# Two gated FFN layers: the second product is started inside the first, six of its eight output chunks at a time

## The edit

Both FFNs now call one function, ffn_core. The second product is cut in two. Its output chunks 0 to 5 (B1, banks 0 to 5) are computed hidden chunk by hidden chunk between the chunks of the first product, which runs two chunks ahead and uses banks 6 and 7. Chunks 6 and 7 (B2) follow in a second pass over all 32 hidden chunks, in banks 0 and 1, which are evacuated before it. That pass loads all 8 groups of W2 once more, whole. The gates of all four token tiles are spread before the loop, into GBF. HB has its dependencies by hidden chunk instead of as a whole. The diff of the first FFN (the second is changed alike):

```diff
+        GBF = self.sb("GBF0", [128, T], BF16, es)
         for tt in range(NTT):
             col = tt * 512
-            for hg in range(NC):
-                w1b = W1B[hg % 2]
-                tw = em.dma("gpsimd", ... w1d[g] ..., after=w1b.wdeps())
-                for hq in range(4):
-                    hc = hg * 4 + hq
-                    Ph = self.P[hc % 2]
-                    (8 matmuls into Ph, then the activation into HB)
+            Pg = self.P[2]
             bg = em.op("tensor", lambda e, c=col: e.matmul(
                 Pg.ap[:], self.OB1.ap[:], GRB.ap[0:1, c:c + 512], start=True, stop=True), ...)
-            bg2 = em.op("vector", lambda e: e.tensor_copy(GB.ap[:], Pg.ap[:]), ...)
-            for hg in range(NC):
-                w2b = W2B[hg % 2]
-                tw = em.dma("gpsimd", ... w2d[g] ..., after=w2b.wdeps())
-                for hq in range(4):
-                    for oc in range(NC):
-                        (one matmul into self.P[oc])
-            for oc in range(NC):
-                (two vector operations: P[oc] to XR[oc])
+            bg2 = em.op("vector", lambda e, c=col: e.tensor_copy(
+                GBF.ap[:, c:c + 512], Pg.ap[:]), ...)
+
+        self.ffn_core("f0", w1d, w2d, 8, 40, AF.Gelu_apprx_tanh, HB, W1B, W2B, GBF, evac0)
+
+    def ffn_core(self, tag, w1d, w2d, b1_off, b2_off, act, HB, W1B, W2B, GBF, evac):
+        HBc = [Buf(HB.ap[:, h * 512:(h + 1) * 512]) for h in range(FC)]
+        for tt in range(NTT):
+            def emit_A(hc):
+                hg, hq = hc // 4, hc % 4
+                w1b = W1B[hg % 2]
+                if hq == 0:
+                    tw = em.dma("gpsimd", ... w1d[g] ..., after=w1b.wdeps())
+                Ph = self.P[6 + hc % 2]
+                (8 matmuls into Ph, then the activation into HBc[hc])
+            def emit_B1(hc):
+                w2b = W2B[hg % 2]
+                if hq == 0:
+                    tw = em.dma("gpsimd", ... w2d[g] ..., after=w2b.wdeps())
+                for oc in range(6):
+                    P = self.P[oc]
+                    (one matmul)
+            def emit_B2(hc):
+                w2b = W2B[hg % 2]
+                if hq == 0:
+                    tw = em.dma("gpsimd", ... w2d[g] ..., after=w2b.wdeps())
+                for oi, oc in enumerate((6, 7)):
+                    P = self.P[oi]
+                    (one matmul)
+            emit_A(0)
+            emit_A(1)
+            for hc in range(FC):
+                if hc + 2 < FC:
+                    emit_A(hc + 2)
+                emit_B1(hc)
+            for oc in (0, 1):
+                evac(oc, tt, self.P[oc], GBF)
+            for hc in range(FC):
+                emit_B2(hc)
+            for oc in (2, 3, 4, 5):
+                evac(oc, tt, self.P[oc], GBF)
+            for oi, oc in enumerate((6, 7)):
+                evac(oc, tt, self.P[oi], GBF)
```

More of the change, by code:

```diff
@@ L737, in l0_ffn @@
         GROW.read(g3); GRB.wrote(g3)
-        Pg = self.P[2]
+        GBF = self.sb("GBF0", [128, T], BF16, es)
         for tt in range(NTT):
             col = tt * 512
-            for hg in range(NC):
-                w1b = W1B[hg % 2]
-                tw = em.dma("gpsimd", lambda e, g=hg, b=w1b: e.dma_start(
-                    out=b.ap[:], in_=w1d[g]), after=w1b.wdeps())
-                w1b.wrote(tw)
-                for hq in range(4):
-                    hc = hg * 4 + hq
-                    Ph = self.P[hc % 2]
[L750 to L764, removed]
+            Pg = self.P[2]
             bg = em.op("tensor", lambda e, c=col: e.matmul(
@@ L768, in l0_ffn @@
             GRB.read(bg); Pg.wrote(bg)
-            bg2 = em.op("vector", lambda e: e.tensor_copy(GB.ap[:], Pg.ap[:]),
-                        after=Pg.rdeps() + GB.wdeps())
-            Pg.read(bg2); GB.wrote(bg2)
-            for hg in range(NC):
-                w2b = W2B[hg % 2]
-                tw = em.dma("gpsimd", lambda e, g=hg, b=w2b: e.dma_start(
-                    out=b.ap[:], in_=w2d[g]), after=w2b.wdeps())
-                w2b.wrote(tw)
-                for hq in range(4):
-                    hc = hg * 4 + hq
-                    for oc in range(NC):
[L780 to L789, removed]
@@ L790, in l0_ffn @@
-            for oc in range(NC):
[L791 to L802, removed]
+            bg2 = em.op("vector", lambda e, c=col: e.tensor_copy(
+                GBF.ap[:, c:c + 512], Pg.ap[:]), after=Pg.rdeps() + GBF.wdeps())
@@ new lines, in l0_ffn, with evac0 @@
+            Pg.read(bg2); GBF.wrote(bg2)
+        def evac0(oc, tt, P, GBFb):
+            col = tt * 512
+            tmp = TMP[oc % 2]
+            e1 = em.op("vector", lambda e, Pp=P, o=oc, t=tmp, c=col: e.scalar_tensor_tensor(
+                t.ap[:], Pp.ap[:], self.CP.ap[:, 40 + o:41 + o], GBFb.ap[:, c:c + 512],
+                ALU.add, ALU.mult),
+                after=P.rdeps() + GBFb.rdeps() + tmp.wdeps() + self.CP.rdeps())
+            P.read(e1); GBFb.read(e1); tmp.wrote(e1)
+            e2 = em.op("vector", lambda e, o=oc, t=tmp, c=col: e.scalar_tensor_tensor(
+                self.XR[o].ap[:, c:c + 512], self.XR[o].ap[:, c:c + 512], 2.0,
+                t.ap[:], ALU.mult, ALU.add),
+                after=[e1] + self.XR[oc].wdeps())
+            tmp.read(e2); self.XR[oc].wrote(e2)
@@ L803, in l0_ffn @@
+        self.ffn_core("f0", w1d, w2d, 8, 40, AF.Gelu_apprx_tanh, HB, W1B, W2B, GBF, evac0)
         em.barrier()
         es.close()
+    def ffn_core(self, tag, w1d, w2d, b1_off, b2_off, act, HB, W1B, W2B, GBF, evac):
+        em = self.em
+        HBc = [Buf(HB.ap[:, h * 512:(h + 1) * 512]) for h in range(FC)]
+        for tt in range(NTT):
+            col = tt * 512
+            def emit_A(hc):
+                hg, hq = hc // 4, hc % 4
+                w1b = W1B[hg % 2]
+                if hq == 0:
+                    tw = em.dma("gpsimd", lambda e, g=hg, b=w1b: e.dma_start(
+                        out=b.ap[:], in_=w1d[g]), after=w1b.wdeps())
+                    w1b.wrote(tw)
+                Ph = self.P[6 + hc % 2]
+                mm = None
+                for kc in range(NC):
+                    mm = em.op("tensor", lambda e, k=kc, q=hq, P=Ph, b=w1b, c=col: e.matmul(
+                        P.ap[:], b.ap[:, q * 1024 + k * 128: q * 1024 + k * 128 + 128],
+                        self.XB[k].ap[:, c:c + 512],
+                        start=(k == 0), stop=(k == NC - 1)),
+                        after=(w1b.rdeps() + self.XB[kc].rdeps() +
+                               (Ph.wdeps() if kc == 0 else [])))
+                    w1b.read(mm); self.XB[kc].read(mm)
+                Ph.wrote(mm)
+                ev = em.op("scalar", lambda e, P=Ph, h=hc: e.activation(
+                    HBc[h].ap, P.ap[:], act,
+                    bias=self.CP.ap[:, b1_off + h:b1_off + h + 1], scale=1.0),
+                    after=Ph.rdeps() + HBc[hc].wdeps() + self.CP.rdeps())
+                Ph.read(ev); HBc[hc].wrote(ev)
+            def emit_B1(hc):
+                hg, hq = hc // 4, hc % 4
+                w2b = W2B[hg % 2]
+                if hq == 0:
+                    tw = em.dma("gpsimd", lambda e, g=hg, b=w2b: e.dma_start(
+                        out=b.ap[:], in_=w2d[g]), after=w2b.wdeps())
+                    w2b.wrote(tw)
+                for oc in range(6):
+                    P = self.P[oc]
+                    mm = em.op("tensor", lambda e, q=hq, o=oc, b=w2b, h=hc, Pp=P: e.matmul(
+                        Pp.ap[:], b.ap[:, q * 1024 + o * 128: q * 1024 + o * 128 + 128],
+                        HBc[h].ap, start=(h == 0), stop=(h == FC - 1)),
+                        after=(w2b.rdeps() + HBc[hc].rdeps() +
+                               (P.wdeps() if hc == 0 else [])))
+                    w2b.read(mm); HBc[hc].read(mm)
+                    if hc == FC - 1:
+                        P.wrote(mm)
+            def emit_B2(hc):
+                hg, hq = hc // 4, hc % 4
+                w2b = W2B[hg % 2]
+                if hq == 0:
+                    tw = em.dma("gpsimd", lambda e, g=hg, b=w2b: e.dma_start(
+                        out=b.ap[:], in_=w2d[g]), after=w2b.wdeps())
+                    w2b.wrote(tw)
+                for oi, oc in enumerate((6, 7)):
+                    P = self.P[oi]
+                    mm = em.op("tensor", lambda e, q=hq, o=oc, b=w2b, h=hc, Pp=P: e.matmul(
+                        Pp.ap[:], b.ap[:, q * 1024 + o * 128: q * 1024 + o * 128 + 128],
+                        HBc[h].ap, start=(h == 0), stop=(h == FC - 1)),
+                        after=(w2b.rdeps() + HBc[hc].rdeps() +
+                               (P.wdeps() if hc == 0 else [])))
+                    w2b.read(mm); HBc[hc].read(mm)
+                    if hc == FC - 1:
+                        P.wrote(mm)
+            emit_A(0)
[12 more added lines that the diff above has]
+                evac(oc, tt, self.P[oi], GBF)
@@ L1124, in l1_ffn @@
         SROW.read(g1); HI.read(g1); GRB.wrote(g1)
-        Pg = self.P[2]
```

(27 more changed lines are left out.)

## The program it belongs to

```python
# layer 0 FFN (x is (8, 2048, 1024), W1 1024x4096, W2 4096x1024, all f32)
scores = einsum('bsd,d->bs', x, w_router)
top_scores, top_idx = top_k(scores, S // 2)
h = gelu(selected @ W1 + b1)                   # tanh form
processed = h @ W2 + b2
out = x.at[top_idx].add(sigmoid(top_scores)[:, :, None] * processed)

# layer 1 FFN
selected = weights > threshold[:, None]        # weights = x @ w_r + b_r, threshold by top_k
hidden = gelu(x @ W1 + b1)                     # exact form
out = where(selected, hidden @ W2 + b2, x)

x = layernorm(x + out)                         # after each
```

## The kernel as it stood

| what | value |
|---|---|
| time, median of 2 runs | 3619.07 us (3617.93 to 3620.21) |
| the profiled execution's own time | 3618.23 us |
| its span on the slowest core (core 6) | 3616.6 us |
| spans of the 8 cores | 3590.7 to 3616.6 us, granted clock 0.735 to 0.739 |
| TensorE busy with matmuls | 2295.8 us (63%) |
| VectorE, ScalarE, GpSimd busy | 1245.1, 968.7, 565.0 us |
| moved by this core's DMA | 191.91 MB, mean 53 GB/s |
| loads of FFN weights | 4 times 32, 1024 KB each |
| chain that ended last: TensorE, VectorE, DMA | 43%, 18%, 14% of the span |

### Its profile

How to read it: one execution, slowest core, us unless ns; L and a number is a source line. 1 busy time by engine, 2 the same in 40 slices (tenths; PEclk the granted TensorE clock), 3 DMA queues, 4 the chain that set the end, 5 groups by cost and what they waited for, 6 DMA issues and landing times.

```text
span 3616.6 us, 28529 instructions; the slowest of 8 cores (3590.7 to 3616.6 us)
## 1 busy us (share of the span) xinstructions
PE 2295.8 (63%) x7902; PEld 805.7 (22%) x7902; DVE 1245.1 (34%) x1905; ACT 968.7 (27%) x1369; POOL 565.0 (16%) x528
## 2 busy tenths in 40 slices
PE   2676676766766764258888852455754268888841
PEld 1211111111111121023333320122220023333310
DVE  1222222232223227520010146887657411011065
ACT  0053443533533512120210212243532020120111
POOL 0000000000000003300000015665334200000024
PEclk9856556566565576579999975678875589999965
DMA  6100000000000010137677620601110156676612
GB/s 159 24 1 7 4 4 7 1 7 7 1 7 1 0 24 0 24 60 127 117 123 128 113 55 10 104 30 47 43 48 0 24 93 117 122 127 117 123 23 93
DMA packets 39111, 191.91 MB, mean 53 GB/s; under 512 B 3697, under 2 KB 12210, under 8 KB 19634
## 3 DMA queue, kind: packets, MB, share of 16 engines
q0 software_dynamic: 23040, 155.23, 24.6%
q1 hardware_dynamic: 15794, 34.58, 3.0%
q10 hardware_dynamic: 128, 0.26, 0.0%
HBM read 336.85 MB, written 12.60 MB: 97 GB/s over the span
## 4 chain that ended last, share of the span: by engine, by line
PE 43%; DVE 18%; DMA 14%; issue 8%; ACT 7%; POOL 5%; another core or an unknown queue 2%; DVEq 1%; ACTq 0%; POOLq 0%; SPq 0%
PE P L495 8%; PE P L467 6%; PE P L752 4%; PE P L1139 4%; PE P L435 4%; PE P L1168 4%; PE P L781 4%; ACT PBt L476 3%; DMA W2B<-W2g 3%; DMA X1B<-W1g 3%; DMA W1B<-W1g 3%; DMA X2B<-W2g 3%; PE P L1053 2%; PE P L569 2%
## 5 line engine op out<-in xcount | busy, mean ns | idle before, releaser
L476 ACT ACTIVATE PBt<-P,BSP 128x512 bf16<-128x512 f32 x640 | 432.4, 686 | 580.7 <-PE P L467 572.5
L495 PE MATMUL P<-PBt,VT 128*65 128x512 bf16 x640 | 387.3, 605 | 158.1 <-DVE PBt L484 110.4
L467 PE MATMUL P<-QA,KA 68*128 68x512 bf16 x640 | 385.7, 623 | 8.0 <-DVE KA L444 8.0
L484 DVE TENSOR_TENSOR PBt<-PBt,M 128x512 bf16<-128x512 bf16 x256 | 108.7, 425 | 525.4 <-ACT PBt L476 525.1
L752 PE MATMUL P<-XB,W1B 128*128 128x512 bf16 x1024 | 243.5, 401 | 38.5 <-DMA W1B<-W1g 38.1
L1139 PE MATMUL P<-XB,X1B 128*128 128x512 bf16 x1024 | 237.5, 393 | 40.0 <-DMA X1B<-W1g 38.9
L781 PE MATMUL P<-HB,W2B 128*128 128x512 bf16 x1024 | 227.2, 381 | 40.7 <-DMA W2B<-W2g 37.6
L1168 PE MATMUL P<-HB,X2B 128*128 128x512 bf16 x1024 | 227.0, 381 | 37.3 <-DMA X2B<-W2g 34.2
L495 PEld LDWEIGHTS P<-PBt,VT 128*65 128x65 bf16 x640 | 83.4, 130 | 583.4 <-issue 583.4
L760 ACT ACTIVATE HB<-P,CP 128x512 bf16<-128x512 f32 x128 | 88.0, 687 | 394.1 <-PE P L752 394.0
L1147 ACT ACTIVATE HB<-P,CP 128x512 bf16<-128x512 f32 x128 | 88.0, 687 | 386.7 <-PE P L1139 386.6
(11 more groups left out here) (255 smaller groups left out, 2862.7 us busy)
## 6 DMA issues: line engine op xcount, KB each, us to landing
W1B<-W1g POOLq DMA_DIRECT2D x32, 1024.0 KB, 9.6
W2B<-W2g POOLq DMA_DIRECT2D x32, 1024.0 KB, 10.0
X1B<-W1g POOLq DMA_DIRECT2D x32, 1024.0 KB, 9.5
X2B<-W2g POOLq DMA_DIRECT2D x32, 1024.0 KB, 9.6
XR<-xT SPq DMA_DIRECT2D x8, 1024.0 KB
RTA<-rt_bf SPq DMA_DIRECT2D x32, 256.0 KB
OTB<-ot_bf SPq DMA_DIRECT2D x8, 1024.0 KB
yT<-XR SPq DMA_DIRECT2D x8, 1024.0 KB
```

Of the source, the lines that this page charges most:

```text
L467: kb=ka, qb=qa: e.matmul(P.ap[:], kb.ap[0:68, k * 128:(k + 1) * 128], qb.ap[0:68, q:q + 512], start=True, stop=True),
L476: tex = em.op("scalar", lambda e, P=psc, b=pb, bc=bcol: e.activation(b.ap[:], P.ap[:], AF.Exp, scale=0.125, bias=BSP.ap[:, bc:bc + 1]), af ...
L484: tmk = em.op("vector", lambda e, b=pb, jj=j: e.tensor_tensor(b.ap[:], b.ap[:], M01.ap[:, jj * 512:(jj + 1) * 512], ALU.mult), after=pb.wd ...
L495: f=first, l=last: e.matmul(P.ap[0:65, :], VT.ap[:, (k * H + hh) * 65:(k * H + hh) * 65 + 65], b.ap[:], start=f, stop=l),
```

## Timing with the edit

Run time went up by 5.0%.

The changed kernel takes 3801.62 us (median of 11 runs). Against the kernel before, the ratio is 1.0497, 95% interval 1.0471 to 1.0523: 5% slower, or 3799 us from the 3619.07 us first measured.

What follows compares the result with a forecast made beforehand. The prediction took DMA weight loads to bound both FFNs: 24 loads a tile, eight tiles, 1229 us at 6.4 us each, 1286 us at 6.7, 194 us more than before. Predicted 3815 us, range 3760 to 3895.

Steps and rivals of the forecast that it cites:

- Overlapping the two products has little to win: Both FFNs: GELU and evacuations hardly show among TensorE's 156.5 us of waits, so overlapping the products gains little.
- The two small terms: Around the FFN loops: spreading the gates first adds some 8 us in all; a shorter last evacuation gives back about as much.
- DMA sets the end all through, 24 loads a tile: Merged stage and second pass: weight loads set the time, 24 x 6.4 = 154 us a tile at full rate.
- TensorE's clock hides behind the loads: Second pass: TensorE's clock may fall to 0.50, but this hides behind the weight loads.
- The strongest way to no loss: FFN weight loads: 164 GB/s no ceiling, back-to-back loads 4.8 us each, 138 us a tile, kernel about 3630 us.

## Afterwards

### Why the prediction was right, and which terms were mis-sized

The prediction was 3815 us (3760 to 3895), slower by over 2%, because the second pass loads eight more W2 groups per token tile and DMA bounds the FFNs. Measured were 3801.62 us and 1.0497 times the kernel before.

**The main cause is the 64 added weight loads of 1.05 MB.** With the second pass left without loads the kernel took 3481 and 3483 us; with them, 3797 to 3804. That is 315 us, 4.9 us for each load. Two other runs agree: with only the used quarter of each group loaded it took 3614.27 us, no different from the kernel before (0.9993, 0.9956 to 1.003), though still 132 us above the kernel without those loads; the kernel before with the loads alone, unused, took 3866.95 us, 250 us more. And the DMA moved 259.02 MB in place of 191.91, which is 64 loads of 1.05 MB.

**"Overlapping the two products has little to win" was wrong.** The prediction found that GELU and evacuations hardly show among TensorE's waits and stopped there. But 156.5 us of waits for weights were to be had. In the kernel before only the two buffers of one weight turn at a time: a load of 8 to 11 us, half a microsecond of issuing and 7.08 us of matmuls make some 17 us for two groups, where the matmuls alone take 14.1. In the merged stage the two weights have four buffers between them and a group's matmuls take 12.1 us, so most of a load is hidden: the merged stages of both FFNs wait 36 us for weights. Without the added loads the change gains 133 us of 3615 (3.7%). The net is 315 - 133 = 182 us, and the ratio puts it at 180. The prediction's sum took this gain in without naming it, since it counted loads alone and none of the old waits.

**The two small terms were too small, and cancelled.** The prediction had some 8 us for spreading the gates first and about as much back from a shorter last evacuation. The first weight matmul now starts 13.7 us (first FFN) and 11.1 us (second) later behind the last matmul of the threshold search, 25 us in all. From the start of the last weight matmul to the cast that follows the evacuation it is 4.0 us in place of 11.5, and 5.6 in place of 17.9, 20 us less.

**"DMA sets the end all through, 24 loads a tile" held as a sum, and in the merged stage only nearly as a cause.** The prediction had 8 x 12.8 = 102 us for the merged stage and 8 x 6.4 = 51 us for the second pass, and then 6.7 in place of 6.4 us a load for latency. Measured, as a mean of the eight tiles, were 105.6 us up to the first matmul of the second pass and 54.0 us from there, 6.6 and 6.75 us a load, and (641 + 635) / 192 = 6.65 over all. So each part came out near its estimate. But the merged stage isn't bound by DMA alone: its matmuls take 97 us by themselves, and TensorE was busy for 99 to 100 of the 105.6. In the first 60 us of the first tile, with four loads brought in ahead, TensorE set the pace and was busy for 19.66 to 20.00 of every 20 us; in the next tiles the DMA engines were full, at 167 to 171 GB/s, and TensorE waited 4 to 8 us per tile for weights. Loads and matmuls are balanced there. It is in the second pass that TensorE waits for more than half of the time.

**"TensorE's clock hides behind the loads" was half right.** The granted clock did fall, to 0.67 over the first pass and 0.59 in its last 20 us: the first group of 8 matmuls took 1.9 us, the next, after 7.4 us without work, 3.4, and matmuls of 379 ns became 631. With two buffers, a buffer's matmuls stand between two of its loads, 3.5 us of them in place of 1.7, and the DMA engines were busy for only 0.91 of the time. With the same bytes loaded in halves, up to four on their way, the pass fell to 51 us, the DMA share rose to 0.98, and the kernel took 3760.61 us, 38 us less, at a clock of 0.57. So the chain through the buffers cost 38 us of the 180. How much of it a clock at full rate would save is open: with 14 matmuls added behind each group of the pass, which raised the granted clock there to 0.85, the kernel took 3793.53 us, but the added matmuls also delayed the real ones. The low clock also reached into the next merged stage, whose first 24 matmuls took 5.3 to 8.2 us, against 5.3 in the kernel without the added loads; what that costs is not shown either.

**The strongest way to no loss fell.** It held that loads could overlap to 4.8 us each. Where both sides had work in plenty, the DMA engines wrote 163 to 171 GB/s at a share of 0.96 to 1.02, 6.1 us a load at best. The Trainium skill, "DMA: Bandwidth & Descriptors", section Specifications, gives some 358 GB/s as the limit of HBM for one core. The weights are f32 in HBM and bf16 in SBUF, and with the added loads the core read 134 MB more from HBM (471.07 in place of 336.85) for 67 MB more written; so 171 GB/s written are 342 GB/s read. The traces stay just under that limit, but no run changed the read side alone, so whether it is the limit here stays open.

### What to carry to other kernels

Before weights are loaded a second time to free PSUM banks or to interleave two products, divide the bytes added by the rate at which the DMA engines are seen full, compare the time with what the overlap can win, and load only the columns that the second pass uses. Balance loads against matmuls stage by stage: a tile whose mean is balanced still waits in a stage with 1.7 us of matmuls for a 6.2 us load, and nothing gives back there what another stage spares. Where a stage runs on two buffers, read one turn of a buffer (issue, landing, matmuls); if the DMA share is under one while TensorE waits, more and smaller loads on their way can help without one byte less, as they did here by 38 us.

### What the runs showed of the hardware that was not expected

- A load's landing is far from proportional to its size. Loads of 0.26 MB, in pieces of 1 KB in HBM, landed in 4.7 us (3.7 to 7.3), those of 1.05 MB in 9.8 us: a quarter of the bytes in half the time, in both cases with up to one other load on its way. The Trainium skill, "DMA: Bandwidth & Descriptors", section Anatomy of one DMA, gives 2.0 us fixed and 436 GB/s for one DMA issued by GpSimd. By that a load that reads 2.1 MB would be an estimated 6.8 us, and one that reads 0.52 MB 3.2 us; the traces are above both, with eight cores loading and two loads sharing the engines.
- Half loads of 0.52 MB, four on their way, did better (share 0.98, 159 GB/s) than whole ones, two on their way (0.91, 150 GB/s). The Trainium skill, "DMA: Bandwidth & Descriptors", section Rules for kernel authors, advises 1 MiB or more per DMA for most bandwidth; here, with two whole buffers, four loads of half the size did better than two.
- TensorE and the DMA engines can both be full: 94 matmuls of 512 columns in 20.00 us at granted clock 1.00, beside 163 GB/s written into SBUF. The matmuls show no slowing under that load: 379 ns in the median, before and after.
